# Low halves of the expert weights by one VectorE operation in place of a ScalarE pass and a GpSimd subtraction

**Profiler page.** One profiled execution on the slowest core, in us unless ns is written; L12 is line 12 of the kernel. 1 busy time (PEld: TensorE's weight loads), 2 busy tenths in 40 slices (PEclk: granted clock), 3 DMA queues, 4 the chain that ended last, 5 costly groups with the idle time before them and its releaser, 6 DMA issues.

```text
span 417.6 us, 9468 instructions
## 1 busy us (share of the span) xinstructions
PE 305.5 (73%) x2760; PEld 236.1 (57%) x2761; DVE 310.5 (74%) x860; ACT 226.6 (54%) x378; POOL 224.2 (54%) x266
## 2 busy tenths in 40 slices
PE   3646979799797997997768549998998989940000
PEld 1233665685655766574565439887997979830000
DVE  2897987969998888887775507676776767725995
ACT  1606628547485762859535337675675657630064
POOL 0220416636366471665846605677676887764820
PEclk9966969979999998999998959999999999985555
DMA  7202021031110302100001921322232232208323
GB/s 235 79 0 76 2 75 40 13 96 33 58 51 19 97 29 75 36 16 25 28 13 46 146 64 55 91 81 81 67 91 69 71 86 78 69 6 278 124 84 119
DMA packets 29530, 29.27 MB, mean 70 GB/s; under 512 B 4396, under 2 KB 25133, under 8 KB 29376
## 3 DMA queue, kind: packets, MB, share of 16 engines
q1 hardware_dynamic: 24960, 20.51, 17.9%
q0 software_dynamic: 4544, 8.44, 6.6%
HBM read 17.22 MB, written 12.62 MB: 71 GB/s over the span
## 4 chain that ended last, share of the span: by engine, by line
PE 38%; DVE 29%; POOL 11%; issue 10%; DMA 8%; ACT 2%; SPq 1%; POOLq 0%; DVEq 0%; ACTq 0%
PE ps L551 13%; PE ps L567 13%; POOL sorted_x L1276 8%; DVE inverse L833 5%; DMA sorted_x<-rows,slot 3%; PE ps L455 3%; DVE gated L839 3%; DVE relu L1162 3%; PE ps L529 2%; DMA xt<-in_xT 2%; DVE both L825 2%; DVE bst L1169 2%; PE ps L410 1%; PE ps L465 1%; PE ps L446 1%
## 5 line engine op out<-in xcount | busy, mean ns | idle before, releaser
L1314 POOL DMA_INDIRECT routed_y<-ys,unit_id x78 | 82.2, 1054 | 23.1 <-issue 22.0
L1276 POOL DMA_INDIRECT sorted_x<-rows,slot x64 | 67.6, 1057 | 18.9 <-issue 18.9
L455 PEld LDWEIGHTS ps<-sh_raw,hid 128*128 128x128 f32 x512 | 68.9, 201 | 13.9 <-ACT hid L654 4.6
L654 ACT ACTIVATE hid<-ps 128x512 f32<-128x512 f32 x64 | 37.4, 597 | 68.6 <-PE ps L446 68.5
L455 PE MATMUL ps<-sh_raw,hid 128*128 128x128 f32 x512 | 70.7, 286 | 2.4 <-ACT hid L654 2.4
L1142 DVE TENSOR_SCALAR hid_h<-hid 128x512 f16<-128x512 f32 x78 | 34.1, 437 | 45.3 <-ACT hid L719 45.3
L551 PE MATMUL ps<-x1t,rt_w 128*128 128x256 f16 x468 | 59.0, 277 | 1.7 <-issue 1.2
L567 PE MATMUL ps<-rt_w,hid_h 128*128 x624 | 57.4, 219 | 0.1
L1144 DVE SCALAR_TENSOR_TENSOR hid_l<-hid,hid_h 128x512 f16<-128x512 f32 x78 | 54.1, 694 | 2.7
L567 PE MATMUL ps<-rt_w,hid_l 128*128 x312 | 54.4, 219 | 0.0
L446 PE MATMUL ps<-x1t,sh_w 128*128 128x512 f16 x192 | 53.1, 394 | 0.0
(11 more groups left out here) (155 smaller groups left out, 550.7 us busy)
## 6 DMA issues: line engine op xcount, KB each, us to landing
xs<-sorted_x SPq DMA_DIRECT2D x39, 129.0 KB
stage<-in_w_rt SPq DMA_DIRECT2D x8, 512.0 KB, 4.6
rt_w<-routed_y SPq DMA_DIRECT2D x8, 512.0 KB, 7.5
xt<-in_xT SPq DMA_DIRECT2D x8, 256.5 KB, 3.7
out<-sh_raw SPq DMA_DIRECT2D x8, 256.0 KB, 2.3
routed_y<-ys,unit_id POOLq DMA_INDIRECT x78, 2.4
sorted_x<-pad SPq DMA_DIRECT2D x9, 129.0 KB, 4.8
sh_raw<-in_w_sh SPq DMA_DIRECT2D x1, 1024.0 KB, 7.0
```

Of the source, the lines that this page charges most:

```text
L455: mm = nc.tensor.matmul(Y[:, t * C:(t + 1) * C], HID[f % 4][:, t * P:(t + 1) * P], sh_raw[:, 1, f * P:(f + 1) * P], start=(f == 0 and t == ...
L654: nc.scalar.activation(HID[f % 4], FCB[f % 2], ACT.Gelu, scale=1.0 / (SW * SX)).then_inc(hid_done, 1)
L1276: g_.indirect_dma_start(sorted_x, bass.IndirectOffsetOnAxis(ap=slot[c.par][:, k, t:t + 1].bitcast(U32), axis=0), rows[src][:, t, :], None) ...
L1314: g_.indirect_dma_start(routed_y, bass.IndirectOffsetOnAxis(ap=unit_id[u.buf][:, k:k + 1].bitcast(U32), axis=0), ys[u.buf][:, k, :], None, ...
```

**Timings so far.**

| | us |
|---|---|
| median of 3 runs | 420.27 |
| lowest and highest run | 418.67, 422.47 |
| span of the profiled execution | 417.6 |
| VectorE busy | 310.5 (74%) |
| TensorE busy | 305.5 (73%) |
| ScalarE busy | 226.6 (54%) |
| GpSimd busy | 224.2 (54%) |

**Task.**

```
xx = x shifted by one token
k, v, r = (x * mix + xx * (1 - mix)) @ W.T            for key, value, receptance
y  = wkv scan over time of (k, v), decay w = -exp(time_decay)
x  = layernorm(x + (sigmoid(r) * y) @ W_output.T)

routing: top 2 of 8 experts per token, softmax weights
h_sh = gelu(x @ Wfc_sh.T);  shared_out = h_sh @ Wproj_sh.T    2 shared experts, 512 hidden
h_r  = gelu(x @ Wfc_r[e].T); expert_out = h_r @ Wproj_r[e].T  8 routed experts, 512 hidden
x  = layernorm(x + shared_out + sum of the 2 weighted expert_out)
```

**Modification.** The scaling pass of ScalarE and the subtraction of GpSimd (with its `hold_wait`) are removed, and the semaphore `w_scaled` with them. VectorE computes the low half in one operation, `stage * 64 - high`, from the unscaled `stage`. It waits for `w_high`, and stands in VectorE's step between `gaps` of `q` and `split_rows` of `c`. The result is the same, and `w_low` is signalled by VectorE.

```diff
@@ ScalarE
-            def scaled_weights(c):
-
-                nc.scalar.activation(stage[c.par][:, :], stage[c.par][:, :], ACT.Copy, scale=SW).then_inc(w_scaled, 1)
-
@@ ScalarE, step
                     shared_gelu(q, 2)
                     shared_gelu(q, 3)
-                if c is not None:
-                    scaled_weights(c)
                 if q is not None:
                     for f in range(4, SF - 2):
@@ VectorE
+            def low_weights(c):
+
+                high, low = (rt_w[:, bass.ds(c.n, 1), s, :].rearrange("p a n -> p (a n)") for s in range(2))
+                dve.wait_ge(w_high, c.n + 1)
+                v.scalar_tensor_tensor(out=low, in0=stage[c.par][:, :], scalar=SW, in1=high,
+                                       op0=ALU.mult, op1=ALU.subtract).then_inc(w_low, 1)
@@ VectorE, step
                 if q is not None:
                     gaps(q)
                 if c is not None:
+                    low_weights(c)
                     split_rows(c)
@@ GpSimd
-            def low_weights(c):
-
-                high, low = (rt_w[:, bass.ds(c.n, 1), s, :].rearrange("p a n -> p (a n)") for s in range(2))
-                pool.wait_ge(w_high, c.n + 1)
-                pool.wait_ge(w_scaled, c.n + 1)
-                hold_wait(0)
-                g_.tensor_tensor(low, stage[c.par][:, :], high, ALU.subtract).then_inc(w_low, 1)
-
@@ GpSimd, step
                     numerator_a(c)
                     numerator_b(c)
-                    low_weights(c)
```

More of the change, by code:

```diff
@@ L232, in build @@
         w_high = sem("w_high")
-        w_scaled = sem("w_scaled")
         w_low = sem("w_low")
```

**Effect.** Run time went down by 2.8%.

| us | before | after |
|---|---|---|
| median (4 runs each) | 419.47 | 405.71 |
| lowest and highest run | 416.15, 422.47 | 404.53, 408.31 |
| span of the profiled execution | 417.6 | 406.5 |

The ratio is 0.9719, 95% interval 0.967 to 0.9769: 9.7 to 13.8 us less, and 2.8% faster at the middle. The ratio is made from executions in the faster of the chip's two states alone and is not the quotient of the two medians; by the medians the gain is 13.8 us, by the ratio 11.8. Measured again in a later comparison, the same kernel gave 405.06 us and 0.9695 (0.9634 to 0.9756). The forecast was 410.8 us, in a range of 405 to 416.

The account below looks back on a forecast made before the run. VectorE was taken to pace the chunk pipeline, held by GpSimd's `low_weights` subtraction. The terms -10.56 + 0.15 + 1.0 + 0.6 + 1.4 - 2.1 = -9.5 us took the 420.27 us median to 410.8 us, range 405 to 416.

Parts of the forecast that it names:

- (a): VectorE in chunks 0 to 5: time `both` and `gated` halves are held by GpSimd's subtraction is removed, 10.56 us gained.
- (b): GpSimd: its own 8 x 2.1 us of subtraction, freed, is worth nothing beyond the held time.
- (c): ScalarE: the removed scaling pass, about 1.2 us a chunk, is worth nothing; up to 9.6 us without slack.
- (g): TensorE's clock drops in chunks 1, 2 and 5: half of a possible 4.1 us comes back, -2.1 us.
- The added operations: VectorE: eight new operations of 1.22 us, nearly all hidden in waits for `x1`, TensorE and `num`: +0.15 us, uncovered 9.8.
- (d): GpSimd's first scatters stretched by the new operation in chunks 3 to 7: 0.2 us each, +1.0 us.
- (e): Reload of `stage`, moved later, flies beside the fourth scatter's landing: 0.2 us in each of three steps, +0.6 us.
- (f): `both` on VectorE meets GpSimd's `ap_` again in chunks 4 to 6, 1.39 us instead of 0.69: +1.4 us.
- rival 1: All of TensorE's clock comes back and no new collision costs anything: -14.5 us, 405.8 us; chance 0.16.
- Rival 2: GpSimd's row of scatters becomes the bound and takes much back: 418.1 us, or 414.0 with half that loss; chance 0.24.
- rival 3: Slower: the new VectorE operation is held by scatters and holds the next one, 3.1 us a step: 434.8 us; chance 0.03.
- rival 4: Something else holds the `gated` half, which stays slow, leaving only additions: 420 to 421 us; chance 0.05.

Follow-up runs that it names:

- Experiment 1: Kernel before, with GpSimd's subtraction also waiting until both halves of `gated` are written, all work kept: 414.61 us, ratio 0.9962.
- experiment 2: Kernel before without ScalarE's scaling pass, GpSimd subtracting from the unscaled weights: 416.54 us, ratio 1.0015.
- Experiment 3: Kernel before with GpSimd's subtraction cut to 2 of 1024 columns, scaling pass kept, no new VectorE operation: 403.45 us, ratio 0.9706.
- experiment 4: Changed kernel with the new VectorE operation cut to 2 of 1024 columns: 402.86 us, ratio 0.970.
- experiment 7: Changed kernel with the new VectorE operation done twice in its place: 414.50 us, ratio 0.9911.
- experiment 6: Changed kernel with a weight buffer for each expert, so SP's loads no longer wait for `w_low`: 405.34 us, ratio 0.9703.
- Experiment 5: Changed kernel with the new operation moved behind `add_shared`, to the end of VectorE's step: 420.12 us, ratio 1.0068.
- experiment 9: Changed kernel with the new operation done twice and a weight buffer for each expert: 414.50 us, ratio 0.9894.

**Why the prediction was right, and where not.**

The forecast was a gain of 9.5 us; measured are 9.7 to 13.8. The direction, the cause and the size of what was removed were right; what was added was charged too much and in part for the wrong reason. Point by point:

- **(a), the held time: right.** All halves are short after, and `both` of chunk 0 too. Experiment 1 sharpens it: I had read the meeting with `gated` as the fault, but a meeting with the cast costs as much. That nothing was held in chunks 6 and 7 before was a matter of timing: in experiment 1 the subtraction held VectorE in chunks 6 and 7 as well.
- **(b) and (c), the freed time of GpSimd and ScalarE, 0: right** (experiments 1, 2 and 3 against 4). A scaling pass takes 1.05 us, not the 1.2 that I took.
- **(a) and (g) together, -12.7: right.** Experiment 3, the removal alone, is 12.3 us faster (0.0294 x 418; 10.4 to 14.2 by its interval). Of the waits for the attention output, 2.54 us in sum before, 1.15 are left (0.35 and 0.80, in other chunks), about the half that I took for the clock. In the profile of the changed kernel run again 0.85 are left.
- **The added operations, +0.15: too small, and its reasons right only in part.** The waits for `x1` filled up as written. The waits for `num` were no cover: in chunks 4 to 6 they are 0.86, 0.84 and 0.75 us, for 0.88, 0.86 and 0.76 before. The rows of experiment 7 show why. GpSimd's last scatter ends when `both` has ended (121.75 + 1.47 = 123.22 and 122.48 + 0.69 = 123.17; in the changed kernel 142.84 and 142.80), and `ap_` and `num` follow it, so this wait moves along with VectorE and takes up none of its delay. What sticks out behind the `x1` wait therefore shows in the time. From the slots of chunk 2 to those of chunk 3 it is 24.18 us, where 25.07 less the held 1.94 is 23.13: 1.05 us more, and 1.22 - 0.19 = 1.03 had been said to stick out there. Two chunks on, where nothing had been held, it is 23.65 us for 23.39: 0.26 more, where 0.37 had been said. By that reading, an estimate, the term is 1.03 + 0.72 + 0.37 = 2.1 us and not 0.15, which is about what the medians have against experiments 3 and 4; the ratios don't show it. That one operation uses all the cover there is, experiment 7 showed: the next costs 1.2 us a chunk. The casts to `slot` in question, two after and then two before:

```profile
104.23 0.17 DVE L974 CAST slot<-slot_f 128x8 int32<-128x8 f32 x1
...
128.41 0.17 DVE L974 CAST slot<-slot_f 128x8 int32<-128x8 f32 x1
```

```profile
114.37 0.17 DVE L974 CAST slot<-slot_f 128x8 int32<-128x8 f32 x1
...
139.44 0.17 DVE L974 CAST slot<-slot_f 128x8 int32<-128x8 f32 x1
```

- **(d), stretched scatters, +1.0: seen on GpSimd,** 1.18 to 1.29 us in chunks 1 to 4 for 0.96 to 1.08 in experiment 4. The full 1.22 us a step, which the prediction worked out beside it from the rule on the ports, was not charged. That the 0.2 to 0.3 us lie on the path is not shown. **(e), the moved load, +0.6: right for this place only.** Two chunks show landing waits of 2.08 and 1.66 us for 1.5, and without them the time is the same (experiment 6). In the first profile the wait of 2.08 stands, with a scatter of 1.91 us behind it, in front of the 2.11 us wait for `num` of chunk 3, so there it may have cost about 1 us. Experiment 5 has the upper end.
- **(f), `both` against `ap_` in chunks 4 to 6, +1.4: this step failed.** `both` is 0.69 us after in every chunk but chunk 1; in chunks 2 and 3 it even fell from 1.39. GpSimd's last scatter is held instead, and VectorE waits for `num`. Experiments 7 and 9 show that these are two forms of one cost. It was there before as the wait for `num`, so it should not have been added.
- **Where the miss lies:** the gain was 2.3 us more than forecast by the ratio, 4.3 by the medians. The additions were booked at 0.15 + 1.0 + 0.6 + 1.4 = 3.15 us; the changed kernel against experiments 3 and 4 has them at 0 by the ratios and at about 2 by the medians. Part of the miss is therefore in these additions, (f) above all; the rest is within the spread of the runs and stays open. The steps of the removal were the right size.
- The units phase was not quite a constant: 13.0 us at the slots are 11.1 at the end of the profiled execution. Its first matmuls come 12.0 us earlier, and their second group takes 2.70 us for 1.47 before; in the second profile of the changed kernel it takes 1.47 again.
- By the sign that the prediction set itself, chunk 6's slots 7 to 13 us earlier and a units phase of the same length, it is at the edge and beyond: 13.0 and 14.0 us in the two profiles, and a units phase that is about 1 us longer in the first.

The measured time, 405.71 us, is that of rival 1 (405.8 us), while the gain by the ratio, 11.8 us, lies halfway between the forecast and rival 1 (14.5). Rival 1 was right to leave out (f), and wrong in that not all of the clock came back. Rival 2 was right in what it names, the balance of the two chains, and wrong in its price. Rivals 3 and 4 fell with the 1.22 us of the operation and the 0.43 us halves. How often the clock falls in a given step stays open: it differs between profiles of one kernel.

**What to carry to other kernels.**

An operation on GpSimd that nobody waits for can still be the most expensive one of a step, when VectorE's operations are held by it: look for one operation with two durations, and for what runs on GpSimd at its start. Moving it into GpSimd's idle time only moved the hold here; doing its work on VectorE at 1.22 us was cheaper here than the 1.5 to 2.0 us for which it was held, and a wait in front covered part of it. A wait that follows from the engine's own operations a little earlier covers nothing. When an edit moves a semaphore that also frees a buffer, look at what transfer it now starts, and what small transfer someone waits for then.

**What was not expected.**

- A cast of 8 values per partition was held for 1.8 us by a GpSimd subtraction, so the hold is not limited to VectorE operations with two tensor inputs.
- A 512 KB load issued within 1 us of a scatter raised the wait for its landing from 1.5 to between 3.1 and 3.7 us, and the kernel lost 12 us by it in five chunks, more than the 8 us by which the waits themselves grew. Issued 2.4 us before the scatter it cost nothing measurable.
- Two chains that meet in excluding operations can swap who waits without a change in the period: 25.1 us a chunk with GpSimd late or in time.
